# Fetching the experts' answers in the next block instead of at the end of the expert block, and summing them on VectorE in the linear part

## What was changed

The semaphores that count landed scatters move from the expert block to the object `Answers`, so that they live beyond the block. The waits for the last ten scatters move into `fetch`, and `fetch` is called at the start of the next part (by SyncE and ScalarE, as before) and no longer at the end of the expert block. This holds for both expert blocks. In the linear part the sum of the two answers moves from GpSimd to VectorE; VectorE sums chunk c + 1 behind adding chunk c onto x, and ahead of the statistics of chunk c.

```diff
 class Answers:
+    NY = 10
     def __init__(self, k, name, space):
...
-        self.sems = self.s_back + [self.s_sum, self.s_x]
+        self.s_out = [sem(f"out{b}") for b in range(self.NY)]
+        self.sems = self.s_back + [self.s_sum, self.s_x] + self.s_out
+
+    def sent_out(self, engine, i):
+        if i >= 0:
+            engine.wait_ge(self.s_out[i % self.NY], 16 * (i // self.NY + 1))
 
     def fetch(self, engine, j):
         k = self.k
+        for i in range(k.NT - self.NY, k.NT):
+            self.sent_out(engine, i)
         rows_of_all = self.src[j * k.N:(j + 1) * k.N, :].rearrange("(p t) d -> p t d", t=k.T)
         for c in range(k.C):
             engine.dma_start(self.back[:, c, j], rows_of_all[:, c * CT:(c + 1) * CT, :]).then_inc(self.s_back[c], 16)
...
 # experts, SyncE
-                for i in range(NT - NY, NT):
-                    sent_out(sp, i)
-                given.fetch(sp, 0)
...
 # experts, ScalarE
-                for i in range(NT - NY, NT):
-                    sent_out(act, i)
-                given.fetch(act, 1)
...
 # linear
             @block.sync
             def _(sp):
+                taken.fetch(sp, 0)
...
                 nc.gpsimd.memset(half[:], -0.5).then_inc(s_h, 1)
                 for c in range(C):
-                    taken.both(pool, nc.gpsimd, c)
-                    if c:
-                        norm.power(pool, c - 1)
-                norm.power(pool, C - 1)
+                    norm.power(pool, c)
...
             @block.scalar
             def _(act):
+                taken.fetch(act, 1)
...
                 v = nc.vector
+                taken.both(dve, v, 0)
                 v.memset(rows[:, :, P:P + 1], 1.0)
                 for c in range(C):
                     taken.onto_x(dve, c)
+                    if c + 1 < C:
+                        taken.both(dve, v, c + 1)
                     norm.stats(dve, c)
...
 # attention with decay
         def sync(sp):
+            if taken:
+                taken.fetch(sp, 0)
             pass
...
         def scalar(act):
+            if taken:
+                taken.fetch(act, 1)
             m.ready(act)
```

More of the change, by code:

```diff
@@ L1445, in experts @@
     NT = k.NT
-    NB, NY, NH, LEAD = 12, 10, 3, 4
+    NB, NY, NH, LEAD = 12, given.NY, 3, 4
     slots, answers = k.slots[name], given.src
@@ L1480, in experts @@
         s_ld = [sem(f"load{b}") for b in range(NB)]
-        s_out = [sem(f"out{b}") for b in range(NY)]
+        s_out, sent_out = given.s_out, given.sent_out
         s_tx, s_xT, s_wc, s_g, s_h1, s_hT, s_y, s_yw = (
@@ L1490, in loaded @@
             engine.wait_ge(s_ld[i % NB], 16 * (i // NB + 1))
-        def sent_out(engine, i):
-            if i >= 0:
-                engine.wait_ge(s_out[i % NY], 16 * (i // NY + 1))
         def values(engine, row, i, m, top_value):
```

## What the kernel has to compute

```python
x = x + _L0_ffn_ref(_layernorm(x))     # experts, first mixture:  sum over 2 chosen experts of weight * answer
x = x + _L1_attn_ref(_layernorm(x))    # linear attention
x = x + _L1_ffn_ref(_layernorm(x))     # experts, second mixture: gated
x = x + _L2_attn_ref(_layernorm(x))    # attention with decay
...
def body(acc, p):
    w1e, b1e, w2e, b2e, ce = p
    h = jax.nn.relu(xf @ w1e + b1e)
    y = h @ w2e + b2e
    return (acc + y * ce[:, None], None)
```

## Baseline

| what | value |
|---|---|
| median of 3 runs | 1335.4 us |
| range | 1329.63 to 1336.56 us |
| the profiled execution, its own time | 1338.25 us |
| its span in the profile | 1336.5 us |
| TensorE busy (matmul) | 1079.5 us, 81% |
| VectorE busy | 849.3 us, 64% |
| ScalarE busy | 697.7 us, 52% |
| GpSimd busy | 610.5 us, 46% |
| first expert block ends, linear part starts | about 458 to 460 us |
| second expert block ends, attention with decay starts | about 675 to 677 us |

### Its profile

How to read it: one execution, slowest core, us unless ns; L and a number is a source line. 1 busy time by engine, 2 the same in 40 slices (tenths; PEclk the granted TensorE clock), 3 DMA queues, 4 the chain that set the end, 5 groups by cost and what they waited for, 6 DMA issues and landing times. The chain is left out here.

```text
span 1336.5 us, 25543 instructions
## 1 busy us (share of the span) xinstructions
PE 1079.5 (81%) x8297; PEld 706.2 (53%) x8306; DVE 849.3 (64%) x2811; ACT 697.7 (52%) x1333; POOL 610.5 (46%) x918
## 2 busy tenths in 40 slices
PE   7876777779289463499937999869977999899998
PEld 3222232327189452399925777634435777644544
DVE  6799999986457455377668777643657777730201
ACT  4785656644045331133227888637857888542221
POOL 4489889862645436454426555210016766200000
PEclk9799999999599775699959999969988999999999
DMA  2999000040147302211120000020612000000000
GB/s 63 179 184 179 2 1 0 0 128 23 47 127 203 96 1 52 50 53 50 32 67 1 3 2 3 2 59 3 216 53 73 3 3 2 2 1 0 17 0 16
DMA packets 89154, 66.80 MB, mean 50 GB/s; under 512 B 15438, under 2 KB 74844, under 8 KB 89020
## 3 DMA queue, kind: packets, MB, share of 16 engines
q1 hardware_dynamic: 83324, 53.65, 18.9%
q0 software_dynamic: 4544, 9.38, 2.1%
q10 hardware_dynamic: 1152, 2.10, 0.4%
HBM read 36.52 MB, written 28.59 MB: 49 GB/s over the span
## 5 line engine op out<-in xcount | busy, mean ns | idle before, releaser
L1092 POOL TENSOR_TENSOR moe_weights<-moe_weights 128x1024 f32<-128x1024 f32 x64 | 150.9, 2358 | 35.3 <-DVE moe_weights L986 34.7
L797 PE MATMUL bank<-moe_weights,ident 128*128 128x512 f32 x256 | 128.1, 624 | 46.2 <-POOL moe_weights L1092 43.0
L986 DVE TENSOR_TENSOR_SCAN moe_weights<-bank,state,dBx 128x512 f32<-128x512 f32 x128 | 157.3, 1271 | 2.2
L1547 POOL DMA_INDIRECT moe_answers<-moe_yw,moe_xg x78 | 84.1, 1078 | 95.4 <-DVE moe_yw L1737 53.8
L2746 DVE CUSTOM_DVE_ANT_0 decay_below<-bank,decay_q_mask 128x256 bf16<-128x256 f32 x256 | 96.3, 421 | 37.4 <-PE bank L2551 36.7
L2746 DVE CUSTOM_DVE_ANT_0 window_below<-bank,window_q_mask 128x192 bf16<-128x192 f32 x256 | 80.1, 354 | 38.6 <-PE bank L2551 37.2
L797 PEld LDWEIGHTS bank<-moe_weights,ident 128*128 128x128 f32 x256 | 44.9, 192 | 104.0 <-POOL moe_weights L1092 67.1
L2683 ACT ACTIVATE moe_back<-bank 128x512 f32<-128x512 f32 x128 | 76.3, 598 | 33.6 <-PE bank L2566 32.9
L897 ACT ACTIVATE bank<-moe_weights,A 128x512 f32<-128x512 f32 x128 | 83.2, 683 | 18.6 <-DVE moe_weights L986 17.3
L1633 PE MATMUL bank<-moe_xgT,moe_wac 128*128 128x128 f32 x624 | 85.4, 281 | 1.4 <-DVE moe_wac L1716 1.4
L1648 PE MATMUL bank<-moe_weights,moe_hT 128*128 x624 | 83.1, 277 | 0.4 <-issue 0.4
(11 more groups left out here) (496 smaller groups left out, 2778.2 us busy)
## 6 DMA issues: line engine op xcount, KB each, us to landing
moe_slots<-blank SPq DMA_DIRECT2D x16, 1040.0 KB, 18.5
deep_rows<-token_weights SPq DMA_DIRECT2D x32, 256.0 KB, 3.7
moe_xg<-moe_slots SPq DMA_DIRECT2D x78, 65.0 KB, 1.8
moe_weights<-in_moe_w SPq DMA_DIRECT2D x16, 256.0 KB
moe_weights<-in_moe_w SPq DMA_DIRECT2D x1, 2048.0 KB, 8.4
moe_weights<-in_moe_wu SPq DMA_DIRECT2D x8, 256.0 KB
moe_back<-moe_answers SPq DMA_DIRECT2D x8, 256.0 KB, 5.4
moe_back<-moe_answers ACTq DMA_DIRECT2D x8, 256.0 KB, 6.0
```

Of the source, the lines that this page charges most:

```text
L797: last = nc.tensor.matmul(sum_bank(hh)[:], k.ident[:], hC[:, u % 2, hh, :], start=(n == 0), stop=(n == NS - 1))
L986: v.tensor_tensor_scan(h[:, u % 2, hh, :], decay_bank(u, hh)[:], dBx[:, u % 2, hh, :], state[:, n, hh:hh + 1], ALU.mult, ALU.add).then_inc ...
L1092: g.tensor_tensor(hC[:, u % 2], h[:, u % 2], Cs[:, u % 2, None, :].to_broadcast([P, H, CW]), ALU.mult).then_inc(q_hC, 1)
L1547: nc.gpsimd.indirect_dma_start(answers, bass.IndirectOffsetOnAxis(index, 0), yw[:, i % NY, :], None)\
```

## On the chip

The edit cost 0.70% of the run time.

The changed kernel takes 1345.38 us (median, 1339.24 to 1349.36), the kernel before 1335.42 us (1329.63 to 1340.32), in runs side by side. The ratio is 1.0070, with a 95% interval of 1.0054 to 1.0086: slower by 9.4 us, between 7.2 and 11.5 us. The profiled execution has a span of 1341.4 us where the one before had 1336.5.

The account below looks back on a forecast made before the run. GpSimd's drain, last at the end of both expert blocks, was taken to set the order, with late fetches behind it on the path. Delays of 2.6 + 3.5 = 6.1 us, less about half a microsecond, gave 1341 us, between 1335 and 1345.5.

Parts of the forecast that it names:

- the first place: First expert block's end into the linear part: first sum 3.3 us later, 2.6 us left after VectorE's quicker sums.
- the second: Second expert block's end into the attention part: VectorE already sums there, so the whole 3.5 us delay counts.
- The drain hides the fetches, and stays: End of both expert blocks: GpSimd's drain ends last, so removed waits and fetches were hidden; nothing shortens it.
- The half microsecond: End of the expert blocks: about half a microsecond off, as the drain may end sooner without the fetches' traffic.
- The other side: Both block ends: fetches lengthen GpSimd's drain, so it ends some 4 us earlier at each; about 1333 us, no chance stated.
- The landing: Start of the part after each expert block: fetches need at least 3.6 us to land before the first sum.
- The 0.8 us given back: Linear part: VectorE's quicker sums make first sum to ScalarE's first centred row about 4.0 us, from 4.8.
- The sum: Both places together: 2.6 + 3.5 = 6.1 us slower, less about half a microsecond, giving 1341 us.

## Looking back

### Why the prediction was right in direction and short in size

The main cause of the loss of 9.4 us is that the fetches of the answers used to run beside GpSimd's drain at the end of the expert block, and now start only behind it. The change counts on the block ending earlier without the fetches. It does not: GpSimd is the last engine at the end of both expert blocks, with its drain ending 5.5 and 5.9 us behind its last instruction before the change and after it, and SyncE and ScalarE had been waiting for it already. The changed kernel took 1.0070 of the time before. With the fetches put back at the end of the blocks and all else left as changed, it took 0.9976; with the fetches moved and the sums left on GpSimd, 1.0050; with VectorE's sums and the fetches moved at the first place alone 1.0029, at the second alone 1.0008. The traces of the changed kernel show the first sum 4.0 us later at the first place and 5.3 us later at the second, with 0.8 us won back behind the first: 8.5 of the 9.4 us. The times of the kernels with one place moved spread too widely to split the loss better than that (7.1 us for the first place and 4.3 for the second, each by two or three microseconds either way).

**The drain hides the fetches, and stays.** The prediction said that the waits and fetches taken out of the block had been hidden under GpSimd's drain, and that nothing in the change shortens it. That held: the drains, recorded from the moment the engine's queue reaches them, last 7.78 to 8.57 us before and 7.77 to 8.56 us after. The half microsecond that I took off, in case the drain ends sooner without the fetches' traffic, was not there. The other side, a drain that is long because of the fetches, with the time at 1333 us, did not happen: behind GpSimd's last instruction the drain takes 5.53 and 5.86 us in the traces with the fetches beside it and in those without. That it is GpSimd's own was shown by 2.76 us of work behind its last scatter, which moved the end of the drain by 2.8 us at both places and the time by 5.6 us.

**The landing was too small.** The prediction took 3.6 us from issue to landing and a fetch that goes out as the next part starts, for 3.3 and 3.5 us later sums (at the first place its own terms, 460.0 + 3.6 against 460.4, give 3.2). 3.6 us is the minimum over all halves of all chunks, and the first sum needs both halves of its chunk: the slower one took 4.1 us at the first place and 4.9 us at the second. The queues also issued 0.4 us behind the meeting of the engines (460.0 against 459.6 us, and 678.2 against 677.8), as the waits for the last ten scatters now stand there and take 0.3 us even when nothing is left to wait for; the prediction put them at nothing. So the first sums came 4.0 and 5.3 us later. This is the term that was mis-sized: 3.3 + 3.5 = 6.8 us were put down, 9.3 us came.

**The 0.8 us given back was real, its reason was not.** The prediction had VectorE's quicker sums save 0.8 us in the linear part. From the first sum to the first centred row it took 4.0 us, as predicted, for 4.8. That the number met is in part luck: 0.28 us of the 4.0 were a wait for the second chunk, and it took 3.8 us where that chunk was there. And with the late fetches and GpSimd summing it took 3.7 us. What was lost before was 1.05 us of VectorE's first add onto x, which took 1.74 us beside GpSimd's second sum and takes 0.69 us alone. A late second chunk removes that as well as a change of engine does. So VectorE's sums pay where the data is there: with the fetches put back the kernel is 3.2 us faster than before (1.3 to 5.1), of which the trace shows 1.5 us; where the rest comes from is open.

**The sum.** With the landing as measured the sum is 4.0 - 0.8 + 5.3 = 8.5 us, 1344 us, and the measured difference of 7.2 to 11.5 us holds it. The measured 1345.4 us lies only 0.1 us under the top of the predicted range, 1335 to 1345.5. 1341 us came out mainly by the minimum of a column where the slower of a pair was needed; the half microsecond taken off for the drain and the 0.3 us of waits at each place did the rest.

### What to carry to other kernels

Before moving work out of a block so that the block ends sooner, look which engine's drain ends last there: work of the others that ends before it is free, and the same work behind the meeting is paid in full, from issue to landing. Where a consumer needs several transfers, size its wait by the last of them, not by the minimum of all. Waits that move along with the work go on the path too, even when what they wait for is long done: ten of them took 0.3 us here. And a filler operation of known length at the end of one engine tells in one run whether that engine is the one that holds the block, and whether its tail overlaps with its own work.

### What the runs showed of the hardware that I had not expected

GpSimd's drain at the end of an expert block, behind 67 and 71 indirect DMAs, ends 5.5 and 5.9 us behind its last instruction, even where that last instruction is a plain addition and the last scatter is 2.8 us back. At the end of the linear part, with no indirect DMA, it ends 0.1 us behind (503.1 + 1.15 against 504.13), and at the end of the first mixer, with four, 0.5 us (328.3 + 3.26 against 331.12). Two drains added earlier in the block bring the last one down to 1.9 us. So an earlier drain takes over a part of the cost, and the long drains are those with many indirect DMAs ahead of them, but it does not follow their number alone (12 of them gave 3.3 and 3.8 us in mid-block, 14 gave 1.9 us at the end), and what it is stays open. These are the rows of the kernel before for the two short ones, by the line of each block:

```profile
L1803 POOLq DRAIN  x1: 1152/1152/1152, 503.1 to 503.1; - x1
```

```profile
L1117 POOLq DRAIN  x1: 3256/3256/3256, 328.3 to 328.3; - x1
```
